# One 512-column mask product ahead of the transposed scores of each head, in place of two of 256 columns behind them

## The chip, the cores and the metric

The kernel runs on the 8 cores of one Trainium2 chip. Each core works on two of the 16 batches, with no traffic between cores. The metric is the device time of the slowest core, in microseconds (us).

## What is computed

A decoder layer in three parts, each with a residual: self-attention, masked cross-attention with 16 heads and rotary positions, and a mixture of eight experts with two chosen. The change touches the cross-attention alone, of which this is the core:

```python
query, key_ = apply_rope(query, cos, sin), apply_rope(key_, cos, sin)
scores = jnp.einsum('bhqd,bhkd->bhqk', query, key_) / jnp.sqrt(jnp.float32(DK))
scores = jnp.where(mask == 0, jnp.float32(-1000000000.0), scores)
attn = jax.nn.softmax(scores, axis=-1)
x = jnp.einsum('bhqk,bhkd->bhqd', attn, value)
```

with 256 queries, 256 keys, a head width of 16, and one mask of 256 by 256 for all heads and batches.

## The kernel before

The program writes out the order of every engine by hand and joins the engines with semaphores. After a first stretch (self-attention of both batches, keys, queries, the transposed mask) comes a loop of 42 steps over the 32 heads of a core (16 heads of each of two batches), and then the experts.

In the loop, TensorE (PE) makes the scores of each head twice. `scores(i)` at step i makes them with the queries on the partitions, in two products of 256 columns (L1433), in one of two banks of the accumulator memory, PSUM. VectorE (DVE) adds the mask and takes the row maxima (`head_max`, L1046). Every fourth step (`work("max", g)`, L1348) TensorE transposes the maxima of four heads, ScalarE (ACT) copies them (L755), and a DMA puts them into a row of the query operand, so that a later product subtracts them.

Eight steps later (`LAG`), `scoresT(i)` makes the scores of the same head with the keys on the partitions, in one of two other banks, `scoresT_ps[i % 2]`, of 128 partitions by 2 x 256 columns. For each half t of the keys it issues two products of 256 columns: keys times queries in the float32 format that takes one pass (`fp32r`, L1452, `start=True`), and then the identity in bfloat16 times the transposed mask `maskT[:, t]` (L1455, `start=False`), which adds the mask. The operand `kstack`/`qstack` is the same for both kinds of scores. Before its products, `scoresT(i)` waits that the maxima have landed (at every fourth head) and that the exponential of head i - 2, which reads the same bank, is done (`wait(pe, probs_ready, i - 1)`). The last product frees ScalarE to take the exponential over all 512 columns (L747).

At steps 13, 17, 21 and so on, `attend(g)` multiplies the probabilities of four heads with the values: 16 products (L1468), called the PV group below. At the first steps of the loop TensorE also runs products of 512 columns of ones in bfloat16 (`keep_warm`, L1291), whose result nobody reads. `DURING` puts further products between the steps: at step 31 the output projection of batch 0 (`wo`, L1250), whose result starts the gate of the experts.

A step therefore issues on TensorE, in this order: `scores(step)`, the filler products (first 12 steps), `scoresT(step - 8)`, then, where due, the transposed maxima, the PV group and the rest. A **block** below is what one `scoresT` issues.

Of the kernel before, what the change touches and what calls it, by code (L numbers as in the profile page):

```python
# [22 lines left out]
P = 128  # L23
# [22 lines left out]
STACK_END = (P - MROWS, P)  # L46
# [104 lines left out]
def wait(engine, semaphore, value):  # L151

    if value > 0:
        engine.wait_ge(semaphore, value)


def decoder_layer(nc, x, ctxT_in, mask, Wq, Wk, weights, w1, b1, w2, b2, cent, routes,
                  c_ident, c_onehot, c_cos, c_sin, out):
    with ExitStack() as stack:
        def sb(name, shape, dt=F32):  # L160
            return stack.enter_context(nc.sbuf_tensor(name, shape, dt))
# [5 lines left out]
        def bank(name):  # L167
            return stack.enter_context(nc.psum_tensor(name, [P, 2, 256], F32))
# [6 lines left out]
        scoresT_ps = [bank("scoresT0_ps"), bank("scoresT1_ps")]  # L175
# [5 lines left out]
        ident_b = sb("ident_b", [P, P], BF16)  # L181
# [20 lines left out]
        maskT = sb("maskT", [P, T, S], BF16)  # L202
# [35 lines left out]
        kstack = sb("kstack", [P, H, S], F32R)  # L238
        qstack = sb("qstack", [P, NB, H, S], F32R)
# [118 lines left out]
        def copied(engine, name, b):  # L358

            engine.wait_ge(work_copied[BANK[name, b]], TURN[name, b])  # L360
# [858 lines left out]
        def _(pe):  # L1219
            t_ = nc.tensor  # L1220
# [217 lines left out]
            def scoresT(i):  # L1438

                b, h = divmod(i, H)  # L1440
                g = i // GROUP
                if i % GROUP == 0:
                    pe.wait_ge(mrow_loaded[g % 2], 16 * (g // 2 + 1))
                if i == 0:
                    pe.wait_ge(loaded["minus"], 16 * NB)
                    copied(pe, "maskT", 0)
                    pe.wait_ge(ident_rounded, 1)
                if i < 2:
                    wait(pe, work_copied[2 + i], USES_BEFORE[2 + i])
                wait(pe, probs_ready, i - 1)  # L1450
                for t in range(T):
                    t_.matmul(scoresT_ps[i % 2][:, t], kstack[0:STACK_END[b], h, t * P:(t + 1) * P],  # L1452
                              qstack[0:STACK_END[b], b, h, :],
                              start=True, stop=False)
                    last = t_.matmul(scoresT_ps[i % 2][:, t], ident_b[:], maskT[:, t], start=False, stop=True)  # L1455
                last.then_inc(scoresT_ready, 1)

            def attend(g):
# [20 lines left out]
            for step in range(STEPS):  # L1479
                if step < HEADS:  # L1480
                    scores(step)
                if step < len(RAMP_WARM):
                    keep_warm(RAMP_WARM[step])
                if 0 <= step - LAG < HEADS:
                    scoresT(step - LAG)
                if step in MAX_STEP:
                    work("max", MAX_STEP[step])
                if step in PV_STEP:
                    attend(PV_STEP[step])
                for name, b in DURING.get(step, []):  # L1490
                    work(name, b)
                for k in range(AHEAD.get(step, 0)):
                    work(*AFTER[sum(n for s_, n in AHEAD.items() if s_ < step) + k])
# [74 lines left out]
```

## Time and profile before

| | us |
|---|---|
| median of three runs | 127.78 (127.46 to 128.33) |
| the profiled execution, device time | 126.76 |
| its span on the slowest core (core 4) | 124.8 |
| spans of the eight cores | 123.0 to 124.8 |
| PE busy | 111.8 |
| DVE busy | 86.4 |
| ACT busy | 67.2 |

The span runs from the first to the last instruction of a core; the device time is 2.0 us longer. A row of a timeline has the start of an instruction, its duration, its engine, its line, the tile that it writes and what it reads, and in brackets how long the engine was idle before it and what released it. Products overlap on TensorE: a product's duration goes from when it is issued until its last result, so what one product costs its engine is the distance between the **ends** (start plus duration) of two products that follow one another, not the duration. PEld is TensorE's weight load, the fixed operand of a product, which runs beside the products.

### The profile page before, as it was taken

The numbers are of one execution on the slowest core, as the hardware profiler recorded it, in microseconds if no ns is written. First come the engines' busy times: TensorE is split into PE (matmuls) and PEld (weight loads), VectorE is DVE, ScalarE is ACT, GpSimd is POOL, SyncE is SP. The second block draws the span as 40 slices with busy tenths as digits, with TensorE's granted clock in tenths as the row PEclk, the third lists the DMA queues.
The fourth block names the chain that finished last, engine by engine and source line by source line (L and its number), as shares of the span: only waits on it lengthen the run. The fifth ranks groups of instructions, "written<-read, shape, count | busy, mean of one in ns | idle before, by whom it ended". The sixth has DMA issues, their size and how long they took to land.

```text
span 124.8 us, 2589 instructions; the slowest of 8 cores (123.0 to 124.8 us)
## 1 busy us (share of the span) xinstructions
PE 111.8 (90%) x866; PEld 89.8 (72%) x866; DVE 86.4 (69%) x369; ACT 67.2 (54%) x136; POOL 62.4 (50%) x85
## 2 busy tenths in 40 slices
PE   7997989978789879999989999989974997999991
PEld 2356768968659558678758778667774997899991
DVE  0165747899878979959669687662379698465942
ACT  4006794261576572476786754576363781458810
POOL 8637999355995499873065000188042378400000
PEclk9999999999999999999999999999999999999999
DMA  1899990004499940044310310000400000000202
GB/s 35 229 269 300 314 270 22 0 3 126 125 147 143 159 66 0 7 126 159 94 51 0 119 55 1 0 1 5 168 3 0 0 5 0 0 0 24 66 0 84
DMA packets 8012, 9.91 MB, mean 79 GB/s; under 512 B 1152, under 2 KB 6496, under 8 KB 8000
## 3 DMA queue, kind: packets, MB, share of 16 engines
q1 hardware_dynamic: 7728, 9.49, 31.0%
q10 hardware_dynamic: 272, 0.26, 0.8%
q8 instruction: 7, 0.11, 0.4%
q14 instruction: 5, 0.04, 0.1%
HBM read 6.02 MB, written 0.52 MB: 52 GB/s over the span
## 4 chain that ended last, share of the span: by engine, by line
PE 41%; DVE 23%; issue 13%; DMA 9%; ACT 7%; POOL 5%; SPq 0%; DVEq 0%; POOLq 0%
DVE scores_ps L1046 7%; DMA probs<-in_Wq 6%; PE scores_ps L1417 5%; PE scoresT_ps L1234 5%; PE work_ps L1250 4%; DVE maxima L1046 4%; PE scoresT_ps L1250 4%; DMA raw_experts<-in_w 3%; PE work_ps L1225 3%; PE scoresT_ps L1417 2%; PE work_ps L1417 2%; PE scores_ps L1234 2%; DVE kept L1090 2%; POOL qstack L526 2%; PE pv_ps L1291 2%
## 5 line engine op out<-in xcount | busy, mean ns | idle before, releaser
L1046 DVE CUSTOM_DVE_ANT_0 scores_ps<-scores_ps,maskN 128x256 f32<-128x256 f32 x64 | 25.4, 450 | 5.8 <-issue 5.4
L747 ACT ACTIVATE probs<-scoresT_ps 128x512 f32<-128x512 f32 x32 | 18.8, 596 | 10.8 <-PE scoresT_ps L1455 9.7
L1452 PE MATMUL scoresT_ps<-qstack,kstack 79*128 79x256 f32 (+1 forms) x64 | 17.8, 341 | 0.4 <-ACT probs L747 0.3
L1455 PE MATMUL scoresT_ps<-maskT,ident_b 128*128 128x256 bf16 x64 | 16.9, 284 | 0.0
L1291 PE MATMUL pv_ps<-const-bfloat16-1.0 128*128 128x512 bf16 x46 | 15.1, 448 | 0.8 <-PEq L1558 0.8
L1433 PE MATMUL scores_ps<-kstack,qstack 79*128 79x256 f32 (+1 forms) x64 | 15.3, 322 | 0.3 <-issue 0.3
L495 POOL TENSOR_TENSOR rs<-var,power_c 128x2 f32<-128x2 f32 x6 | 4.2, 701 | 19.1 <-DVE var L912 19.1
L1452 PEld LDWEIGHTS scoresT_ps<-qstack,kstack 79*128 79x128 f32 (+1 forms) x64 | 12.5, 196 | 1.4 <-ACT probs L747 0.8
L1433 PEld LDWEIGHTS scores_ps<-kstack,qstack 79*128 79x128 f32 (+1 forms) x64 | 9.8, 191 | 3.2 <-issue 2.5
L1046 DVE DVE_READ_ACCUMULATOR2_ANT maxima<- 128x1 f32 x64 | 9.0, 140 | 0.0
L1468 PE MATMUL pv_ps<-probs,vals 128*32 128x256 f32 x128 | 8.6, 385 | 0.0
L900 DVE BATCH_NORM_STATS2 stats<-xr 128x6 f32<-128x256 f32 x12 | 4.5, 418 | 5.8 <-issue 5.7
L1291 PEld LDWEIGHTS pv_ps<-const-bfloat16-1.0 128*128 128x128 bf16 x46 | 4.3, 112 | 5.6 <-issue 4.0
L1455 PEld LDWEIGHTS scoresT_ps<-maskT,ident_b 128*128 128x128 bf16 x64 | 6.2, 97 | 2.9
L489 POOL MEMSET qstack<- 128x2048 f32 x4 | 7.2, 1811 | 0.5 <-DVE rows L935 0.5
L526 POOL TENSOR_TENSOR qstack<-raw_experts,qstack 128x1024 fp32r<-128x1024 f32 x2 | 4.7, 2367 | 4.9 <-DVE qstack L1117 4.9
L526 POOL TENSOR_TENSOR wT_lo<-probs,wT_hi 128x512 fp32r<-128x512 f32 x5 | 6.4, 1293 | 0.7 <-ACT wT_hi L665 0.7
L1225 PE MATMUL work_ps<-ident,rows 128*128 128x128 f32 x32 | 4.8, 279 | 1.9 <-issue 1.1
L526 POOL TENSOR_TENSOR kstack<-probs,kstack 128x512 fp32r<-128x512 f32 x3 | 3.8, 1292 | 5.2 <-ACT kstack L792 5.2
L1225 PEld LDWEIGHTS work_ps<-ident,rows 128*128 128x128 f32 x32 | 3.5, 141 | 3.5 <-issue 2.6
L526 POOL TENSOR_TENSOR rope<-rope 128x256 fp32r<-128x256 f32 x6 | 4.4, 732 | 3.1 <-ACT rope L684 2.1
L1417 PE MATMUL work_ps<-qstack,kstack 128*128 128x256 f32 x24 | 5.3, 286 | 0.0
(299 smaller groups left out, 317.8 us busy)
## 6 DMA issues: line engine op xcount, KB each, us to landing
raw_experts<-in_w SPq DMA_DIRECT2D x4, 512.0 KB, 4.1
kstack<-rope SPq DMA_DIRECT2D x12, 128.0 KB, 4.8
probs<-in_weights SPq DMA_DIRECT2D x5, 256.0 KB, 7.9
qstack<-probs SPq DMA_DIRECT2D x6, 128.0 KB, 4.1
qstack<-rope SPq DMA_DIRECT2D x6, 128.0 KB, 3.2
xr<-in_x SPq DMA_DIRECT2D x2, 256.0 KB, 6.3
vals<-in_ctxT SPq DMA_DIRECT2D x2, 256.0 KB, 8.1
out_dram<-xr SPq DMA_DIRECT2D x4, 128.0 KB, 1.7
```

The costliest lines, as they stand in the source:

```text
L526: return g.tensor_tensor(dst, src, hi.bitcast(F32), ALU.subtract)
L747: a.activation(probs[:, i % NPROBS], scoresT_ps[i % 2][:], ACT.Exp, scale=INV_SQRT_DK).then_inc(probs_ready, 1)
L1046: last = v.tensor_tensor_reduce(ps, ps, maskN[:, t], 1.0, LOWEST, ALU.add, ALU.max, maxima[:, b, t, h:h + 1])
L1225: last = t_.transpose(dst[:, c, t * P:(t + 1) * P], src[:, t, c * P:(c + 1) * P], ident[:])
L1234: last = t_.matmul(dst, left, right, start=i == 0, stop=i == len(terms) - 1)
L1250: last = t_.matmul(dst[:, m], left[l][:, c, m * P:(m + 1) * P], right[r][:, c, :], start=(l, r, m, c) == (0, 0, 0, 0), stop=(l, r) == low ...
L1291: t_.matmul(pv_ps[:].rearrange("p a b -> p (a b)"), nc.const_aps.tensor(1.0, [P, P], BF16), nc.const_aps.tensor(1.0, [P, 2 * S], BF16), st ...
L1417: last = t_.matmul(W(f"out{t}", b)[:, 0], gated[b][part][:, e, t * P:(t + 1) * P], w[:, e, :], start=False, stop=(e, part) == SUMS[-1])
L1433: last = t_.matmul(scores_ps[i % 2][:, t], qstack[0:STACK_END[b], b, h, t * P:(t + 1) * P], kstack[0:STACK_END[b], h, :], start=True, stop ...
L1452: t_.matmul(scoresT_ps[i % 2][:, t], kstack[0:STACK_END[b], h, t * P:(t + 1) * P], qstack[0:STACK_END[b], b, h, :], start=True, stop=False)
L1455: last = t_.matmul(scoresT_ps[i % 2][:, t], ident_b[:], maskT[:, t], start=False, stop=True)
L1468: last = t_.matmul(pv_ps[VW * j:VW * j + VW, g % 2], vals[b][:, t, h0 + j, :], probs[:, (GROUP * g + j) % NPROBS, t], start=t == 0, stop=t ...
```

## The change

In `scoresT` the two mask products go, and one takes their place at the head of the block: it covers all 512 columns of the bank and opens the accumulation (`start=True`). The two products of keys and queries come behind it and add to it (`start=False`). The semaphore for ScalarE moves to the last of these. The waits ahead of the block stay as they are.

```diff
-                for t in range(T):
-                    t_.matmul(scoresT_ps[i % 2][:, t], kstack[0:STACK_END[b], h, t * P:(t + 1) * P],
-                              qstack[0:STACK_END[b], b, h, :],
-                              start=True, stop=False)
-                    last = t_.matmul(scoresT_ps[i % 2][:, t], ident_b[:], maskT[:, t], start=False, stop=True)
+                t_.matmul(scoresT_ps[i % 2][:].rearrange("p t s -> p (t s)"), ident_b[:],
+                          maskT[:].rearrange("p t s -> p (t s)"), start=True, stop=True, skip_group_check=True)
+                for t in range(T):
+                    last = t_.matmul(scoresT_ps[i % 2][:, t], kstack[0:STACK_END[b], h, t * P:(t + 1) * P],
+                                     qstack[0:STACK_END[b], b, h, :],
+                                     start=False, stop=True, skip_group_check=True)
```

On TensorE in a step with the transposed maxima and a PV group behind it, the queue before holds this (names as in the program; `ident_b` is the bfloat16 identity):

```order
L1433 MATMUL scores_ps<-kstack,qstack 128x256 x2
L1452 MATMUL scoresT_ps<-qstack,kstack 128x256
L1455 MATMUL scoresT_ps<-maskT,ident_b 128x256
L1452 MATMUL scoresT_ps<-qstack,kstack 128x256
L1455 MATMUL scoresT_ps<-maskT,ident_b 128x256
L1348 MATMUL work_ps<-ident,maxima 4x128 x2
L1433 MATMUL scores_ps<-kstack,qstack 128x256 x2
```

The same place in the changed kernel, with the PV group (now L1469) at its end:

```order
L1433 MATMUL scores_ps<-kstack,qstack 128x256 x2
L1451 MATMUL scoresT_ps<-maskT,ident_b 128x512
L1454 MATMUL scoresT_ps<-qstack,kstack 128x256 x2
L1348 MATMUL work_ps<-ident,maxima 4x128 x2
L1433 MATMUL scores_ps<-kstack,qstack 128x256 x2
L1451 MATMUL scoresT_ps<-maskT,ident_b 128x512
L1454 MATMUL scoresT_ps<-qstack,kstack 128x256 x2
L1469 MATMUL pv_ps<-probs,vals 32x256 x8
```

Each block goes from four products to three, with the same 1024 columns in all; nothing else changes its place, and the queues of the other engines hold what they held.

In the first steps of the loop, a filler product of 512 columns stands between the scores and the block. Before:

```order
L1433 MATMUL scores_ps<-kstack,qstack 128x256 x2
L1291 MATMUL pv_ps<-const-bfloat16-1.0 128x512
L1452 MATMUL scoresT_ps<-qstack,kstack 128x256
L1455 MATMUL scoresT_ps<-maskT,ident_b 128x256
L1452 MATMUL scoresT_ps<-qstack,kstack 128x256
L1455 MATMUL scoresT_ps<-maskT,ident_b 128x256
```

And now:

```order
L1433 MATMUL scores_ps<-kstack,qstack 128x256 x2
L1291 MATMUL pv_ps<-const-bfloat16-1.0 128x512
L1451 MATMUL scoresT_ps<-maskT,ident_b 128x512
L1454 MATMUL scoresT_ps<-qstack,kstack 128x256 x2
```

Here the mask product follows another bfloat16 product.

## Rows read from the trace of the kernel before

**Rows 1.** The page: busy time of each engine, its share of the span, instructions.

```profile
PE 111.8 (90%) x866; PEld 89.8 (72%) x866; DVE 86.4 (69%) x369; ACT 67.2 (54%) x136; POOL 62.4 (50%) x85
```

**Rows 2.** Mask products (L1455) by stretch: stretch, length, PE busy, PEld busy, clock, DMA.

```profile
48.30:77.10 28.80, 12.70 (x48) 4.65 (x48) 1.00 0.22 66
77.10:87.20 10.10, 4.15 (x16) 1.54 (x16) 1.00 0.01 2
```

**Rows 3.** Timeline of PE, one step and the PV group.

```profile
66.60 0.47 PE L1433 MATMUL scores_ps<-kstack,qstack 128*128 128x256 f32 x2
66.91 0.28 PE L1452 MATMUL scoresT_ps<-qstack,kstack 128*128 128x256 f32 x1
67.03 0.28 PE L1455 MATMUL scoresT_ps<-maskT,ident_b 128*128 128x256 bf16 x1
67.07 0.36 PE L1452 MATMUL scoresT_ps<-qstack,kstack 128*128 128x256 f32 x1
67.28 0.28 PE L1455 MATMUL scoresT_ps<-maskT,ident_b 128*128 128x256 bf16 x1
...
68.43 1.07 PE L1468 MATMUL pv_ps<-probs,vals 128*32 128x256 f32 x16
69.43 0.50 PE L1433 MATMUL scores_ps<-kstack,qstack 128*128 128x256 f32 x2
```

**Rows 4.** Timeline of PE, bfloat16 products of 512 columns among the others.

```profile
49.49 0.61 PE L1291 MATMUL pv_ps<-const-bfloat16-1.0 128*128 128x512 bf16 x2
...
50.63 0.51 PE L1433 MATMUL scores_ps<-kstack,qstack 79*128 79x256 f32 x2
50.97 0.39 PE L1291 MATMUL pv_ps<-const-bfloat16-1.0 128*128 128x512 bf16 x1
51.01 0.47 PE L1452 MATMUL scoresT_ps<-qstack,kstack 79*128 79x256 f32 x1
...
51.61 0.48 PE L1433 MATMUL scores_ps<-kstack,qstack 79*128 79x256 f32 x2
51.93 0.39 PE L1291 MATMUL pv_ps<-const-bfloat16-1.0 128*128 128x512 bf16 x1
```

**Rows 5.** Timeline of PE, first and last of five fp32r products in a row.

```profile
95.52 0.28 PE L1234 MATMUL work_ps<-third_lo,w1s_hi 128*128 128x256 f32 x1
...
96.00 0.28 PE L1234 MATMUL work_ps<-third_hi,w1s_lo 128*128 128x256 f32 x1
```

**Rows 6.** Timeline, both engines: where DVE waits for PE, and PE for DVE.

```profile
63.00 0.38 PE L1348 MATMUL work_ps<-ident,maxima 128*4 128x128 f32 x2 [0.32 <-DVE maxima L1046]
...
65.59 0.43 DVE L1046 CUSTOM_DVE_ANT_0 scores_ps<-scores_ps,maskN 128x256 f32<-128x256 f32 x1 [1.06 <-issue]
...
66.31 0.14 DVE L1046 DVE_READ_ACCUMULATOR2_ANT maxima<- 128x1 f32 x1
...
66.48 0.28 PE L1455 MATMUL scoresT_ps<-maskT,ident_b 128*128 128x256 bf16 x1
```

**Rows 7.** Timeline, the one block before the projection that waited for ScalarE.

```profile
52.40 0.19 PEld L1452 LDWEIGHTS scoresT_ps<-qstack,kstack 79*128 79x128 f32 x1 [0.38 <-ACT probs L747]
52.41 0.39 PE L1452 MATMUL scoresT_ps<-qstack,kstack 79*128 79x256 f32 x1
...
52.63 0.29 PE L1455 MATMUL scoresT_ps<-maskT,ident_b 128*128 128x256 bf16 x1
```

**Rows 8.** The chain that ended last: start, length, work.

```profile
72.53 0.43 DVE rows L1057
...
77.09 1.45 PE work_ps L1250 x12
...
87.13 4.10 DMA raw_experts<-in_w
...
91.95 2.48 DVE kept L1090 x4
```

**Rows 9.** Timeline of PE, where it waits for the gates.

```profile
95.17 0.40 PE L1378 MATMUL work_ps<-ident,gates 128*96 128x128 f32 x2 [2.31 <-DVE gates L1098]
```

**Rows 10.** Timelines of POOL, the same instruction on core 4 and on core 0.

```profile
82.83 0.85 POOL L513 TENSOR_TENSOR nw<-three_c,nw 128x2 f32<-128x2 f32 x1
...
82.81 0.25 POOL L513 TENSOR_TENSOR nw<-three_c,nw 128x2 f32<-128x2 f32 x1
83.14 0.52 POOL L514 TENSOR_TENSOR rstd<-nw 128x2 f32<-128x2 f32 x1
```

## The prediction

> **What bounds the kernel now.** I read the page first: TensorE is busy 111.8 of 124.8 us [rows 1], so time taken from it may count. Then the granted clock: in the loop it is 1.00, the upper level of 2.4 GHz, and it stays so [rows 2], so no term of the clock enters. The mask products show how many blocks there are: 48 products, so 24 blocks, before 77.1 us, and 16, so 8 blocks, after it [rows 2].
>
> Next the chain that ended last. At 72.53 it runs on DVE, then on PE to the output projection at 77.09, and from there it leaves the loop: through DVE and GpSimd (POOL) to the load of expert weights at 87.13, its rounding and the gate at 91.95 [rows 8]. TensorE meanwhile runs ahead and then waits 2.31 us for the gates [rows 9]. So what is saved in the 8 blocks after 77.09 makes this wait longer and is worth nothing; only what brings the projection at 77.09 forward reaches the end.
>
> Before 77.09 I read PE and DVE side by side, since each paces the other for part of every four steps. After a PV group DVE has waited 1.06 us for fresh scores [rows 6]: PE paces. But then DVE needs longer for a head than PE for a step. Its maxima of the first head end at 66.31 + 0.14 = 66.45. The block before the third pair of scores ends at 66.48 + 0.28 = 66.76 [rows 6], and that pair ends at 66.60 + 0.47 = 67.07 [rows 3]. Two products back to back take 0.24 (below), so 0.07 of the 0.31 was a wait for DVE. From there PE is dense again through two blocks, the maxima, and the PV group to the next first scores. Thus of the four blocks of a regular round two lie on the path (the two before the PV group), and two only lengthen that wait.
>
> **The change, part by part.** *The price of a block now.* Ends [rows 3]: scores 67.07, then 67.19, 67.31, 67.43, 67.56. The block costs 0.49 us for its four products, 0.12 to 0.13 each.
>
> *The price of the new block.* A bfloat16 product of 512 columns behind fp32r scores is in the trace, as a filler. Scores end at 50.63 + 0.51 = 51.14, the filler at 50.97 + 0.39 = 51.36: 0.22; and the other, 51.61 + 0.48 = 52.09 and 51.93 + 0.39 = 52.32: 0.23 [rows 4]. I take 0.23, since the rows are rounded to 0.01 and the other fillers behind scores lie there too. The fp32r product behind the filler ends at 51.01 + 0.47 = 51.48, that is 0.12 later [rows 4]. The second one follows an fp32r product: in the row of five, four steps take 96.00 - 95.52 = 0.48, so 0.12 each [rows 5], though each loads new weights. The new block costs 0.23 + 0.12 + 0.12 = 0.47. **Saving: 0.02 us a block.** Bounds: behind another bfloat16 product the 512 columns cost 0.22 (two fillers take 0.61 for one of 0.39 [rows 4]), so 0.03 a block; and 0.01 if the mask product costs 0.24. That the fp32r products now add to the bank instead of opening it I take at nothing: most of those in that row of five add as well.
>
> A rule of the Trainium skill (TensorE: Matmul & The Clock Gate, Back-to-back issue gap) gives a warm product N / 2.4 ns plus 2.5: 109 ns at 256 columns, 216 at 512. By it the block goes from 437 to 434 ns, and eleven blocks save 0.03 us. The trace agrees for 512 columns (0.22 to 0.23) and not for 256 (0.12 to 0.13), which is why the sum below is larger.
>
> *The block that starts after a wait.* At 52.40 the weight load follows a wait of 0.38 us for ScalarE; its product ends at 52.80 and the first mask product at 52.92 [rows 7], so 0.52 from the load to there. With the mask first, the wait is followed by a bfloat16 load of 4.65/48 = 0.10 us [rows 2] against 0.19 [rows 7], and a product of 512 columns. Alone after a wait this isn't in the trace; a filler takes 0.39 from issue to result [rows 4], so between 0.39 and 0.39 + 0.10 = 0.49. In place of fp32r, mask, fp32r, mask (0.52 + 0.24 = 0.76) come 0.39 to 0.49 and two times 0.12: 0.63 to 0.73. It saves 0.03 to 0.13; I take 0.05, nearer to the ordinary block, as part of the load was overlapped before too.
>
> *Where it counts.* From this block on PE is dense until the first PV group: three blocks on the path, the first of them this one. Then two rounds are regular (2 + 2 blocks). In two rounds DVE has extra work (the centroids before 63.00, where PE waits for the maxima [rows 6], and the attention rows at 72.53 [rows 8]), and PE paces only through the last block: 1 + 1. After the second of these come two more before 77.09. The three blocks before 52.40 count for nothing: ScalarE's own order set that wait. Sum: 3 + 4 + 2 + 2 = 11 blocks, 10 x 0.02 + 0.05 = **0.25 us**. Against the profiled execution: span 124.8 to 124.55, device time 126.76 to 126.5. The median of runs lies 1.02 above that execution, and I take the difference over: 127.78 - 0.25 = **127.5**. Bounds: 11 x 0.01 = 0.1 to 10 x 0.03 + 0.13 = 0.43.
>
> *Edits at nothing.* The semaphore for ScalarE moves to an fp32r product, at the block's end as before; the exponential starts 0.02 earlier and has slack, as the PV group comes two steps later. No DMA or queue moves. Weight loads fall by 32, on a path that runs beside the products; were that cover gone, a load of 0.19 would show, which is the first rival.
>
> **The rivals.** (1) *A weight load comes out into the open; slower.* Before, the second fp32r product of a block was loaded (0.19) behind a mask product with a load of 0.10. Now it is loaded behind another fp32r product, and four of these follow one another: two of the block, two scores. If the second of the block waited for the whole load, it would cost 0.19 instead of 0.12, and the block 0.54, so 0.05 more than now. PE would then pace everywhere: the 0.07 of stall in a round is used up by the first two blocks, and some 20 of the 24 blocks count, 1.0 us: 128.8. It decides (over 1%) from 0.06 a block. Against it: such products go at 0.12 one after another [rows 5]. The same place would be hit if adding right behind the mask product cost something; before, mask products added 0.12 behind their neighbour without harm [rows 3].
>
> (2) *DVE takes all of it; no change, 127.8.* For: half the blocks are lost so already. Against: 1.06 us in which DVE waits [rows 6].
>
> (3) *All 24 blocks count.* Then 23 x 0.02 + 0.05 = 0.51: 127.3. Against: the stalls [rows 6].
>
> (4) *A collision in the gate.* On core 4 a small instruction of POOL takes 0.85 us where on core 0 it takes 0.25 and the next takes 0.52 [rows 10]; core 4's whole run of them ends 0.3 later, and it is the slowest core. A shift by nanoseconds can remove or move it: 0.3 either way, so 127.2 or 127.8. And the gate at 91.95 takes 2.48 us on the path [rows 8], most of it one tiny instruction that runs beside a POOL subtraction of weights. If the shift pulled them apart, some 2 us would go: 125.5. Against: both wait for the same rounding, which doesn't move against them.
>
> **How the numbers follow.** Chances: the forecast 0.51, rival (1) 0.10 (0.06 of it over 1%, the rest 128 to 129), rival (2) 0.15, rival (3) 0.11, the small collision 0.09, the gate pulled apart 0.04. Medians of three runs of this kernel spread by 0.4 to 0.5 either way, which is more than the sum; so the range takes the rivals within it, 126.9 to 128.3, and leaves out the far ends of (1) and (4), and some of the spread. About 1% (1.3 us) is what a measurement of this kernel tells from no change: faster 0.05, within 1% 0.89, slower 0.06.
>
> **What would show it.** In the profile after: ends in a block at 0.23, 0.12, 0.12 behind the scores (right), or 0.19 at the second fp32r product (rival 1). The wait for the third scores of a regular round grows from 0.07 to 0.11, and DVE's wait after a PV group shrinks by some 0.04. The projection starts some 0.25 earlier measured from the first block; the PE's wait for the gates stays near 2.3 or grows by the eight late blocks, up to 0.16. The prediction is wrong if the block isn't shorter by 0.01 to 0.03, if the projection doesn't come forward, or if the small collision changes more than the blocks do.

## The result and the profile after

| | before | after |
|---|---|---|
| median of four runs | 127.97 us (127.46 to 128.33) | 129.38 us (128.64 to 130.14) |
| ratio | | 1.014 (95%: 1.0085 to 1.0195) |
| profiled execution, its span | 126.76, 124.8 (core 4) | 130.14, 128.1 (core 1) |

The change made the kernel slower by 1.4%, where 127.5 us and "within 1%" had been forecast. A ratio, here and below, leaves out executions in which one half of the chip ran at a lower clock and those more than 1.5% above the kernel's fastest; the counts of cores with a fallen clock leave out only the former. The page of the profile after, its row of busy time and three rows of its 40 slices:

```profile
PE 113.2 (88%) x834; PEld 91.8 (72%) x834; DVE 86.3 (67%) x369; ACT 67.3 (53%) x136; POOL 62.3 (49%) x85
...
PE   7997979969789699999899999799809997999991
...
PEclk9999999999999999999999999999985599999999
...
DMA  2999992004899900324401300004000000000202
```

TensorE has 32 products fewer [rows 1] and is busy 1.4 us longer. The clock row says why: in three slices after three quarters of the span the granted clock is below full speed. Before, that row of the page was full in all 40 slices:

```profile
PEclk9999999999999999999999999999999999999999
```

The mean clock after the change, by core:

```profile
core: us from the first to the last instruction, mean granted TensorE clock
core 0: 125.1 us, clock 0.986
core 1: 128.1 us, clock 0.973
core 2: 125.4 us, clock 0.986
...
core 7: 124.6 us, clock 0.985
```

All eight cores have lost some clock; before, seven stood at 1.000 and one at 0.998, with spans of 123.0 to 124.8.

**Did the block do what was forecast?** Timeline of TensorE on core 1, the third step of a regular round, behind the last products of the second (start, duration, engine, line):

```profile
65.73 0.59 PE L1454 MATMUL scoresT_ps<-qstack,kstack 79*128 79x256 f32 x2
66.20 0.47 PE L1433 MATMUL scores_ps<-kstack,qstack 128*128 128x256 f32 x2
66.52 0.39 PE L1451 MATMUL scoresT_ps<-maskT,ident_b 128*128 128x512 bf16 x1
66.56 0.58 PE L1454 MATMUL scoresT_ps<-qstack,kstack 128*128 128x256 f32 x2
```

Read the ends: scores 66.67, mask 66.91, the two fp32r products 67.14. The block costs 0.47 for 0.49 [rows 3], 0.23 or 0.24 for the mask and 0.23 or 0.24 for the pair. From the end of the block before (66.32) to the scores (66.67) there are 0.35 in place of 0.31, so the stall for DVE has grown from 0.07 to 0.11. And from the first scores of the loop to the output projection it takes 40.52 us in place of 40.81, a median over eight cores that spread by 0.3 in all. The forecast was 0.25; it is 0.29.

**Where it went.** The chain that ended last, core 1 (start, length, work), beside [rows 8]:

```profile
76.58 1.45 PE work_ps L1250 x12
...
84.25 2.35 POOL qstack L526
...
86.62 5.59 DMA raw_experts<-in_w
...
92.24 0.69 DVE qstack L1117
92.93 2.46 DVE kept L1090 x4
```

The projection is 0.51 us earlier (0.36 of it because this core's loop began at 35.75 us and the other's at 36.11, which is not the change's doing), so is the issue of the load of expert weights (86.62 for 87.13), and then this load takes 5.59 us where it took 4.10. TensorE waits for what comes of it. Its timeline:

```profile
91.97 0.28 PE L1234 MATMUL work_ps<-third_hi,w1s_lo 128*128 128x256 f32 x1
96.14 0.63 PE L1378 MATMUL work_ps<-ident,gates 128*96 128x128 f32 x2 [3.88 <-DVE gates L1098]
96.42 0.56 PE L1234 MATMUL work_ps<-third_hi,w1s_hi 128*128 128x256 f32 x1
96.78 0.41 PE L1234 MATMUL work_ps<-third_lo,w1s_hi 128*128 128x256 f32 x1
97.00 0.41 PE L1234 MATMUL work_ps<-third_hi,w1s_lo 128*128 128x256 f32 x1
97.21 0.41 PE L1234 MATMUL work_ps<-third_hi,w1s_hi 128*128 128x256 f32 x1
```

3.88 us of waiting in place of 2.31 [rows 9], and behind it the products follow one another at 0.21 where they went at 0.12 [rows 5]. By stretch (length, then busy time of PE and PEld, ..., clock, DMA):

```profile
90.00:95.00 5.00, 2.25 (x20) 2.04 (x18) 2.76 (x4) 1.85 (x3) 1.99 (x1) 1.00 0.03 8
95.20:102.00 6.80, 5.87 (x28) 5.89 (x29) 4.19 (x13) 3.54 (x8) 1.29 (x2) 0.50 0.00 0
102.00:105.00 3.00, 3.00 (x27) 3.00 (x27) 1.87 (x10) 1.30 (x4) 1.40 (x2) 0.99 0.00 0
```

The granted clock was 0.50 (the 1.2 GHz level) for 6.8 us, from just before the wait ended. The difference of the spans, 128.1 - 124.8 = 3.3 us, is then told in two parts. TensorE takes up work at 96.14 in place of 95.17, 0.97 later (the load's 1.49 more, less 0.51 for the earlier issue). From there to the end it needs 31.96 in place of 29.63, 2.33 more, and all this work is as before.

### The profile page after: what moved, and what is told of

Read it like the earlier page. It is cut to its first block, busy times and chain, and to the rows that moved or that the text cites. A ratio compares the mean times of both kernels' runs of the same rounds, so it can differ in the third digit from the quotient of the medians.

```text
span 128.1 us, 2525 instructions; the slowest of 8 cores (124.6 to 128.1 us)
## 1 busy us (share of the span) xinstructions
PE 113.2 (88%) x834; PEld 91.8 (72%) x834; DVE 86.3 (67%) x369; ACT 67.3 (53%) x136; POOL 62.3 (49%) x85
## 4 chain that ended last, share of the span: by engine, by line
PE 47%; DVE 22%; issue 13%; ACT 7%; POOL 5%; DMA 4%; DVEq 0%; POOLq 0%
PE pv_ps L1291 8%; DVE scores_ps L1046 7%; PE scoresT_ps L1234 5%; PE scores_ps L1417 5%; DMA raw_experts<-in_w 4%; PE scoresT_ps L1250 4%; PE work_ps L1250 4%; DVE maxima L1046 4%; PE work_ps L1225 3%; PE scoresT_ps L1417 2%; PE work_ps L1417 2%; PE scores_ps L1234 2%; PE work_ps L1234 2%; DVE kept L1090 2%; POOL qstack L526 2%
## 5 line engine op out<-in xcount | busy, mean ns | idle before, releaser
L1454 PE MATMUL scoresT_ps<-qstack,kstack 79*128 79x256 f32 (+1 forms) x64 | 18.6, 375 | 0.0
L1433 PE MATMUL scores_ps<-kstack,qstack 79*128 79x256 f32 (+1 forms) x64 | 14.6, 312 | 0.2
L1451 PE MATMUL scoresT_ps<-maskT,ident_b 128*128 128x512 bf16 x32 | 12.4, 388 | 0.4 <-ACT probs L747 0.3
L1469 PE MATMUL pv_ps<-probs,vals 128*32 128x256 f32 x128 | 8.6, 385 | 0.0
L526 POOL TENSOR_TENSOR qstack<-raw_experts,qstack 128x1024 fp32r<-128x1024 f32 x2 | 4.7, 2363 | 6.4 <-DVE qstack L1117 6.4
L1225 PE MATMUL work_ps<-ident,rows 128*128 128x128 f32 x32 | 5.3, 296 | 2.1 <-issue 1.4
L526 POOL TENSOR_TENSOR kstack<-probs,kstack 128x512 fp32r<-128x512 f32 x3 | 3.8, 1290 | 6.3 <-ACT kstack L792 6.3
L526 POOL TENSOR_TENSOR wT_lo<-probs,wT_hi 128x512 fp32r<-128x512 f32 x5 | 6.4, 1291 | 0.6 <-ACT wT_hi L665 0.5
L526 POOL TENSOR_TENSOR rope<-rope 128x256 fp32r<-128x256 f32 x6 | 4.4, 731 | 3.1 <-ACT rope L684 2.1
L526 POOL TENSOR_TENSOR w1s_lo<-raw_experts,w1s_hi 128x1024 fp32r<-128x1024 f32 x2 | 4.8, 2383 | 0.9 <-ACT w1s_hi L673 0.9
```

Source lines behind the costliest of these rows:

```text
L526: return g.tensor_tensor(dst, src, hi.bitcast(F32), ALU.subtract)
L1225: last = t_.transpose(dst[:, c, t * P:(t + 1) * P], src[:, t, c * P:(c + 1) * P], ident[:])
L1433: last = t_.matmul(scores_ps[i % 2][:, t], qstack[0:STACK_END[b], b, h, t * P:(t + 1) * P], kstack[0:STACK_END[b], h, :], start=True, stop ...
L1451: t_.matmul(scoresT_ps[i % 2][:].rearrange("p t s -> p (t s)"), ident_b[:], maskT[:].rearrange("p t s -> p (t s)"), start=True, stop=True, ...
L1454: last = t_.matmul(scoresT_ps[i % 2][:, t], kstack[0:STACK_END[b], h, t * P:(t + 1) * P], qstack[0:STACK_END[b], b, h, :], start=False, st ...
L1469: last = t_.matmul(pv_ps[VW * j:VW * j + VW, g % 2], vals[b][:, t, h0 + j, :], probs[:, (GROUP * g + j) % NPROBS, t], start=t == 0, stop=t ...
```

## What the experiments had to tell apart

Two things were new against the forecast, and neither is in the diff: a slower load and a clock that falls. My theory after the first look was a chain: the projection and the late blocks end earlier, the wait for the gates gets longer, and a long wait brings the clock down. Its rivals: the new order of products does something to the clock by itself; or the two are chance and not of this change. The load had no explanation yet. Four figures are read from each run below: the ratio to the kernel before on the same chip; how many of its cores, counted over its timed executions, had a mean granted clock below 0.992; and, as means over the eight cores of its profile, the **load** (from the end of POOL's split at L526 to DVE's rounding at L1117) and the **wait** (of L1378). For the kernel before the last three are 196 of 840 (23%), 3.74 us and 1.74 us; for the changed kernel 30 of 32, 4.62 and 2.75.

## Experiments on the wait

All kernels here compute the whole output; fillers and padding write where nobody reads. **The changed kernel again** (`after_again`).

> The changed kernel again, in more rounds. Theory A (the clock falls because TensorE's wait for the gates has grown: 1.5 to 2.3 us by core before, 2.3 to 3.9 in the changed kernel): a mean clock under 0.99 on most cores again, and 1.0 to 1.5% slower. Theory B (the slow expert-weight load, 5.6 us in place of 4.1 on the slowest core, was an accident of one execution and drew the clock with it): the mean clock is 1.00 in most executions and the time is within 0.5% of before.

1.0095 (1.0056 to 1.0134); 51 of 64 cores with a fallen clock; load 4.49, wait 2.59. So it is no chance.

**A cover over the wait in the changed kernel** (`cover_after`): seven fillers of 512 columns ahead of the transposed gates.

```diff
             for name, b in AFTER[sum(AHEAD.values()):]:
+                if (name, b) == ("gatesT", 0):
+                    keep_warm(7)
```

> The changed kernel with 7 products of 512 columns of ones (7 x 0.22 = 1.5 us) on TensorE ahead of the transposed gates of batch 0, inside its wait. Theory A: the clock stays at 1.00 through that stretch on nearly all cores, and the time falls to 0.2 us under before, about 127.6 (ratio 0.997 to 1.000). Rival (the new order of products costs time by itself, or the load of weights is slower through it): the clock makes no difference to the end, and the ratio stays at 1.01 or more.

0.9994 (0.9958 to 1.0031), 127.25 us. Only 6 of 96 cores fell; the load stays long (4.61), the rest of the wait is 1.17. With the same blocks and the same load, but TensorE busy in the wait, 1.0 to 1.5% is gone: the fall hangs on the wait, not on the order of the products.

**The same cover in the kernel before** (`cover_before`).

> The kernel before with the same 7 products of ones ahead of the gates of batch 0. Theory A (the wait lets the clock fall, in the kernel before too, on about 2 cores in 10, and one such core sets the time): nearly no falls, and 0.2 to 0.5% faster than before, so that the changed kernel with cover is faster than this one by about 0.3 us. Rival (the falls of the kernel before have another cause): clock and time as before.

0.9915 (0.9881 to 0.9948), 126.76 us, 0 of 48 cores fallen, load 3.80, wait 0.28. So the kernel before had been paying as well: in 99 of 105 executions one to four of its eight cores fell, and the slowest core is the time. Only 6 executions had no fallen core; these took 126.0 to 126.9 us, where the median over all is 127.9. The profiled one of [rows 8, 9] was such a one. Under cover on both sides the medians put the change at 127.25 - 126.76 = 0.49 us, near what the load and the projection give: 4.61 - 3.80 - 0.29 = 0.52. The ratios put it at 0.8%, or 1.0 us, with intervals of about 0.35% each: in 4 of the 12 executions of the changed kernel under cover a core still fell, and these took 128.4 to 129.0 us. The size of this rest is therefore known only roughly.

**The kernel before again** (`before_again`).

> The kernel before once more, for a second profile. In the first, the last load of expert weights took 3.3 to 4.2 us by core (mean 3.7) and TensorE waited 1.5 to 2.3 us for the gates; in every profile with a new block the load took 4.5 to 4.8 on the mean. If that is the spread of executions (accident), this profile has 4.5 or so too and a wait of 2.5; if the new block slows the load, it has 3.7 again. Clock below full on about 2 cores in 10, ratio 1.000.

0.9991 (0.9949 to 1.0033); 26 of 96; load 3.46, wait 1.49.

## Experiments on the parts of the change

**The new block for the last 8 heads alone** (`late_only`), then **for the first 24 alone** (`early_only`, with `if i < 24:`).

```diff
-                for t in range(T):
+                if i >= 24:
+                    t_.matmul(scoresT_ps[i % 2][:].rearrange("p t s -> p (t s)"), ident_b[:],
...
+                else:
+                    for t in range(T):
```

> The new block only for heads 24 to 31, which TensorE computes after the output projection has started; heads 0 to 23 keep the old block. Theory A: TensorE runs ahead by 8 x 0.02 = 0.16 us more, the gates come no earlier, so its wait grows by 0.16 (to 1.7 to 2.5 us); no gain, and the clock falls on the cores with the longest waits: ratio 1.000 to 1.010. Rival (the wait has nothing to do with it): ratio 1.000, clock 1.00.

1.0105 (1.0068 to 1.0143); 32 of 48 cores; load 4.83, wait 2.90. The projection is where it was (40.81). This I had taken as worth nothing, and it costs 1%, most of it through the longer load.

> The new block only for heads 0 to 23, those before the output projection. The projection comes 0.25 us earlier as in the changed kernel, and the wait for the gates is as before (1.5 to 2.3 us) unless the load of weights is slower. Theory A in its plain form: clock 1.00 on nearly all cores, ratio 0.998. If the wait grows through the load of weights (all 8 cores closer in step), the clock falls here too and the ratio is about 1.01.

1.0045 (1.002 to 1.007); 69 of 96; load 4.71, wait 2.65; the projection 0.28 earlier (40.53). Early blocks bring the gain, and yet the load is long here too, and in both halves alone. What the halves have in common is fewer products.

**The order alone** (`order_alone`): mask first, still two products of 256.

```diff
-                    t_.matmul(scoresT_ps[i % 2][:, t], kstack[0:STACK_END[b], h, t * P:(t + 1) * P],
-                              qstack[0:STACK_END[b], b, h, :],
-                              start=True, stop=False)
-                    last = t_.matmul(scoresT_ps[i % 2][:, t], ident_b[:], maskT[:, t], start=False, stop=True)
+                    t_.matmul(scoresT_ps[i % 2][:, t], ident_b[:], maskT[:, t], start=t == 0, stop=False,
+                              skip_group_check=True)
+                for t in range(T):
+                    last = t_.matmul(scoresT_ps[i % 2][:, t], kstack[0:STACK_END[b], h, t * P:(t + 1) * P],
+                                     qstack[0:STACK_END[b], b, h, :],
+                                     start=False, stop=True, skip_group_check=True)
```

> The mask ahead of the scores, but in two products of 256 columns: the order changed, no product saved. By the ends in the traces the block should cost 0.24 (0.13 + 0.11) + 0.12 + 0.12 = 0.48, so 0.01 less than before (one change of type in place of two). Theory A: a third of the shift of the changed kernel and falls on 3 to 6 cores in 10, ratio 1.002 to 1.006. Rival (nothing but the merged product brings the fall): as before, 2 in 10, ratio 1.000.

1.0027 (1.0002 to 1.0052); 49 of 96; load 3.98, wait 2.14. Timeline of TensorE of this kernel, core 1:

```profile
66.71 0.47 PE L1433 MATMUL scores_ps<-kstack,qstack 128*128 128x256 f32 x2
67.02 0.39 PE L1452 MATMUL scoresT_ps<-maskT,ident_b 128*128 128x256 bf16 x2
67.17 0.48 PE L1455 MATMUL scoresT_ps<-qstack,kstack 128*128 128x256 f32 x2
```

Ends 67.18, 67.41, 67.65: 0.47, as cheap as the merged block, and the projection comes as early (40.53). I had expected 0.48. The 0.02 come from no longer alternating between fp32r and bfloat16, not from the single product. With 32 products more than the changed kernel, the long load is mostly gone (3.98 for 4.62).

**The merge alone** (`merge_behind`): one product of 512, behind the pair.

```diff
-                              start=True, stop=False)
-                    last = t_.matmul(scoresT_ps[i % 2][:, t], ident_b[:], maskT[:, t], start=False, stop=True)
+                              start=t == 0, stop=False, skip_group_check=True)
+                last = t_.matmul(scoresT_ps[i % 2][:].rearrange("p t s -> p (t s)"), ident_b[:],
+                                 maskT[:].rearrange("p t s -> p (t s)"), start=False, stop=True, skip_group_check=True)
```

> One mask product of 512 columns, behind the two score products: merged, order kept. The block costs 0.12 + 0.12 + 0.23 = 0.47 as in the changed kernel. Theory A: the same falls (7 to 9 cores in 10) and the same 1.0%. Rival (the new order does it): as before, 1.000.

1.0096 (1.0042 to 1.0149); 67 of 96; load 4.45, wait 2.59; projection 0.36 earlier. Fewer products with the old order cost what the change costs. So the number of products is what the kernels with a long load have in common. How can it act on a load?

## The load of weights and the code of TensorE

The profile's list of DMA queues has, beside the data, queues of the kind "instruction", which I take to bring the engines' code. q8 brings packets of 16 KB. In the kernel before, TensorE's products and weight loads together are 1822 records in a core's trace; packets of q8 come seven times in the span, close to one for 256 of them; with 96 or 128 products more, below, they come eight times; and adding or taking products moves them. From this I read q8 as TensorE's code; no record names the engine. The page of the kernel before has them so (queue, kind: packets, MB, share of the time of the 16 DMA engines):

```profile
q8 instruction: 7, 0.11, 0.4%
```

On core 4 one of the seven starts at 85.9 us and has ended before the load is issued at 87.13. The DMA view (the same columns) during the load, kernel before, core 4 (window 87.13 to 91.24):

```profile
DMA packets 145, 0.53 MB, mean 130 GB/s; under 512 B 16, under 2 KB 16, under 8 KB 144
...
q1 hardware_dynamic: 144, 0.52, 37.7%
q14 instruction: 1, 0.01, 0.5%
```

Changed kernel, core 1 (window 86.62 to 92.22):

```profile
DMA packets 146, 0.55 MB, mean 98 GB/s; under 512 B 16, under 2 KB 16, under 8 KB 144
...
q1 hardware_dynamic: 144, 0.52, 26.5%
q8 instruction: 1, 0.02, 1.3%
q14 instruction: 1, 0.01, 0.7%
```

The same 144 packets of the load, and their own time is the same (0.377 x 16 x 4.11 = 24.8 us, 0.265 x 16 x 5.60 = 23.7 us). New is one code packet. It takes 0.013 x 16 x 5.6 = 1.2 us of one of the 16 DMA engines, where a packet of the load takes 0.16. Before, this packet came at 83.4 to 85.9 us on the eight cores, and the load was issued at 85.8 to 87.3; with 64 records fewer ahead of it (32 products and their weight loads) it comes at 86.4 to 88.7, inside the load on all eight.

Why one packet makes a load 1 us longer is seen in the single packets at the end of that load (start, duration and end in us, queue, bytes; those that started after 90.2, and what they hang on):

```
88.729 +1.128 = 89.857 q8 16384
89.843 +0.485 = 90.328 q1 4096
90.301 +0.512 = 90.813 q1 4096
90.809 +0.159 = 90.968 q1 4096
90.965 +0.160 = 91.125 q1 4096
91.121 +0.167 = 91.288 q1 4096
91.285 +0.159 = 91.444 q1 4096
91.440 +0.159 = 91.599 q1 4096
91.595 +0.159 = 91.754 q1 4096

89.396 +0.622 = 90.018 q14 8192
90.015 +0.447 = 90.462 q1 4096
90.453 +0.418 = 90.871 q1 4096
90.867 +0.167 = 91.034 q1 4096
```

The records don't name the engine; but each packet starts 0.003 to 0.03 us before the one above it ends, and no other data packet of the load runs after 90.14. I read it as two engines that were held up by code, the one of q8 with eight packets of the load still to carry. The load is done when its last engine is. Over all 18 profiles (144 cores), the last packet of the load hangs in this way on a q8 packet on 26 cores, on a q14 packet (8 KB, of the same kind; whose code it is, no run shows) on 42, on neither on 76; from issue to the last packet these loads took 4.45, 3.93 and 3.31 us. Where packets of both queues could have been the one ahead, the choice is open; another choice gives 30 and 38 cores, with 4.40 and 3.92 us. For the kernel before, two profiles, it is 0, 1 and 15 cores; for the changed kernel 6, 6 and 4.

A rule of the Trainium skill bears on this (Runtime: NRT & Kernel Launch, Instruction fetch mechanics): the sequencer fetches its code itself by DMA, in blocks of 16 KiB or 256 instructions, and crossing a block is mostly hidden. The trace agrees with the block, 16384 bytes for some 256 records. It is hidden for TensorE itself, whose products follow one another through it in these traces; what it costs is the 0.8 us by which a load of data ends later (4.64 us on the 66 cores with a q8 packet in it, 3.81 on the 78 others).

If this is right, tiny products at the start must move the packet and with it the load, in either kernel. `pad(n)` puts n products of 32 columns ahead of everything; some of the 21 fillers that stand there are taken away, so that the start lasts as long.

```diff
-WARM = {"warm0": 21, "warm1": 2, "warm2": 1, "warm3": 3}
+WARM = {"warm0": 14, "warm1": 2, "warm2": 1, "warm3": 3}
...
+            def pad(n):
+                for _ in range(n):
+                    t_.matmul(pv_ps[0:32, 0, 0:32], nc.const_aps.tensor(1.0, [P, 32], BF16),
+                              nc.const_aps.tensor(1.0, [P, 32], BF16), start=True, stop=True)
...
+            pad(39)
```

**The changed kernel with its 32 products given back** (`pad_after`; 39 tiny, 7 fillers fewer):

> The changed kernel with as many products in TensorE's queue ahead of the loop as the kernel before has in all: 39 tiny ones (32 columns, nobody reads them) and 14 fillers in place of 21 fillers, so 32 products more. In the traces so far queue q8 (kind: instruction) moves a packet of 16 KB at 83.3 to 85.9 us in the kernel before, ahead of the load of the last expert weights (issued at 85.3 to 87.3), which then takes 3.5 to 3.7 us on the mean; with any merged block the packet comes at 86 to 89, inside the load, which takes 4.5 to 4.8. Theory C (the packet carries TensorE's code, comes at a count of its instructions, and holds up the load; the longer load lengthens the wait and the clock falls): the packet is back ahead of the load, the load is at 3.7, the wait at 1.9, falls on 2 to 4 cores in 10, ratio 0.997 to 1.002. Rival (the load is slow for another reason of the new block): load 4.6, 8 cores in 10, 1.01.

1.0014 (0.9973 to 1.0056); 44 of 112; load 4.28, wait 2.35. Part of the way, but the packet was still inside the load on 6 of 8 cores: the packets follow the whole stream, and equal counts did not put it back where it had been.

**The same with the cover** (`pad_cover_after`):

> The changed kernel with the padding and with the 7 fillers in the wait. If the parts add up, the load takes 3.7 us, no clock falls, and the 0.33 us that the new blocks bring ahead of the projection are seen: 0.3 us under the kernel before with cover (ratio 0.9915), so 0.988 to 0.990. If the gain ahead of the projection isn't real: 0.9915.

0.9886 (0.9831 to 0.9941), 126.94 us; 2 of 48 fallen; load 3.93, wait 0.52; packet inside on 1 of 8. The ratio rests on four of six executions; in each of the other two one core fell, and they took 128.9 and 129.3 us.

**The late blocks alone, with their 8 products given back** (`pad_late`, `pad(8)`):

> The kernel with the new block for heads 24 to 31 alone, and 8 tiny products at the start, which give TensorE's queue its old length. Theory C: packet of q8 ahead of the load, load 3.7 us, falls on about 3 cores in 10 against 7 in 10 without the padding, ratio 1.000 to 1.002 against 1.0105. Rival: as without padding.

1.0123 (1.0074 to 1.0172); 30 of 48; load 4.58. A miss: the packet left the load on 4 cores only, and on 6 of 8 the load ended behind a packet of q14.

**The kernel before with 8 products fewer** (`fewer_before`; 10 fillers and three float32 products for 21, as it was meant):

```diff
-WARM = {"warm0": 21, "warm1": 2, "warm2": 1, "warm3": 3}
+WARM = {"warm0": 10, "warm1": 2, "warm2": 1, "warm3": 3}
...
+            for _ in range(3):
+                t_.matmul(pv_ps[:].rearrange("p a b -> p (a b)"), nc.const_aps.tensor(1.0, [P, P], F32),
+                          nc.const_aps.tensor(1.0, [P, 2 * S], F32), start=True, stop=True)
```

> The kernel before, with nothing changed in the loop, but 8 products fewer at the start (3 fillers in float32, some 0.85 us each, stand for 11 in bfloat16). Theory C: the packet of q8 comes inside the load, as with the late blocks alone; the load takes 4.5 us or more, the wait grows to 2.5, and the kernel before becomes as slow as the changed one without any change to its blocks: falls on 6 to 8 cores in 10, ratio 1.005 to 1.01. Rival: nothing moves, 2 in 10, 1.000.

0.9984 (0.9937 to 1.003); 24 of 88; load 3.71. A miss as well. In the trace the three float32 products are six, of some 0.9 us each, so TensorE's queue is only 5 products shorter (1812 records for 1822) and not 8. The packet came 0.3 us later on average than in the first profile of the kernel before (0.8 than in the second) and stayed ahead of the load, so this tells nothing against or for.

After these the count had to be moved by more. **The kernel before with 96 products more** (`before_plus96`; 101 tiny, 5 fillers fewer), which brings the next packet into the load, and **with 128 more** (`before_plus128`; 135 tiny, 7 fewer), which by the theory is a whole packet and must leave things as they were:

> The kernel before with all its blocks, and 96 products more at the start (101 tiny ones and 16 fillers in place of 21 fillers), which is 192 records of TensorE, and against a period of 256 the same as 64 fewer. Theory C: the packet of q8 comes some 64 records later, inside the load, as in the changed kernel; load 4.4 to 4.8 us in place of 3.5 to 3.7, wait 2.4 to 2.8, falls on 6 to 9 cores in 10, ratio 1.006 to 1.012, with no block changed. Rival (something in the new blocks slows the load): load 3.6, 2 in 10, 1.000.

1.0139 (1.0103 to 1.0174), 129.92 us; 27 of 40, three of them for twice as long; load 4.96, wait 2.91; packet inside on 8 of 8. From the first scores of the loop to the projection it takes 40.83 us for 40.81, so the padding costs nothing there. The DMA view of the load on its core 5 (window 87.03 to 92.53), and two rows of its page:

```profile
q1 hardware_dynamic: 144, 0.52, 29.8%
q8 instruction: 1, 0.02, 2.3%
q14 instruction: 1, 0.01, 0.8%
```

```profile
span 128.3 us, 2781 instructions; the slowest of 8 cores (124.2 to 128.3 us)
...
PEclk9999999999999999999999999999985599999999
```

> The control of the padding: the kernel before with 128 products more at the start (135 tiny, 14 fillers), 256 records, a whole period. Theory C: packet ahead of the load as before, load 3.6, falls 2 in 10, ratio 1.000. If padding as such slows the load: as before_plus96.

0.9986 (0.9919 to 1.0054); 24 of 96; load 3.58, wait 1.52; packet inside on none. This ratio rests on 4 of 12 executions; the medians of all executions on this chip, 128.19 here, 129.92 with 96 more and 127.91 for the kernel before, say the same (1.002 and 1.016). The DMA view of the load on its core 3 (window 87.75 to 91.42), with no q8:

```profile
q1 hardware_dynamic: 144, 0.52, 41.8%
q14 instruction: 1, 0.01, 0.5%
```

These two settle the step from the packet to the time. No block of either is touched, and the kernel before with the packet in the load is as slow as the changed kernel (1.0139 and 1.014), with the same clock row; 32 products further it is itself again.

**The changed kernel with 64 products more** (67 tiny, 3 fillers fewer), the packet far from the load, without the cover (`after_plus64`) and with it (`after_plus64_cover`).

> The changed kernel with 64 products more at the start (67 tiny, 18 fillers), 128 records: the packet of q8 comes 64 records earlier than in the kernel before, well ahead of the load. Theory C: load 3.6 to 3.8 us, wait 1.9, falls on 2 to 4 cores in 10, ratio 0.998 to 1.002 (against 1.0095 without padding). Rival: load 4.5, 8 in 10, 1.01.

1.0034 (1.0007 to 1.006); 39 of 104; load 3.83, wait 1.88; packet inside on none. From 1.4 or 1.0% down to 0.3%. What is left may be the late blocks: the wait is 0.1 to 0.4 longer than in the kernel before's profiles (1.74 and 1.49), and more cores fall (38% for 23%); no run shows this apart.

> The same with the 7 fillers in the wait for the gates. Theory A and C together: no falls, load 3.7, and the 0.33 us ahead of the projection in the time: ratio 0.987 to 0.990, under the kernel before with cover (0.9915) and under both kernels. If only the cover counts: 0.9915.

0.9932 (0.9905 to 0.9959), 126.98 us; 1 of 96; load 3.89, wait 0.38.

## What the fall of the clock costs

In the 14 profiles without a cover (112 cores), the clock fell at this place on 56. These had waited 2.69 us on average (1.54 to 3.88), the 56 others 1.87 (0.98 to 3.28). From the transposed gates to the end of the program the 56 cores at full clock need 29.63 us (29.56 to 29.83), 52 with one stretch of 3.4 us at half clock 30.89 (30.46 to 31.26), and 4 with 6.8 us 31.92. So one stretch costs 1.26 us and a double one 2.29. In the four profiles with a cover none of 32 cores fell.

By the Trainium skill (TensorE: Matmul & The Clock Gate, Why this matters for your kernels), an engine left idle between bursts of products falls back to the lower level, so a nest of loops should leave it no long gaps. The trace agrees, with the 3.88 us on the slowest core; and it shows such a fall behind much shorter waits too, down to 1.54 us.

Put together, a core of the changed kernel has 0.29 less up to the projection, 0.88 more in the load (4.62 - 3.74) and 1.26 more behind it: 1.85 us if its clock had not fallen before. Over the median of the kernel before the runs show 1.4 us. That is less, since there too the slowest core is mostly a fallen one. What is left of the rise I take to be the load, and that now nearly all cores fall, some with the double stretch; no run takes these two apart.

## Why the prediction was wrong, step by step

- **The block: right.** 0.49 to 0.47, with 0.23 and two times 0.12. Rival (1), an exposed weight load, is out: the pair costs 0.23 or 0.24.
- **Half of the blocks count: right.** The stall for the third scores went from 0.07 to 0.11 as written, and the projection comes 0.29 earlier for a forecast of 0.25. Rival (2) (DVE takes all) and rival (3) (0.51) are out. The reason for the saving was only half right: the single product of 512 had been priced from the fillers, but `order_alone` has the same 0.47 without it.
- **"No DMA or queue moves": wrong.** This step failed first. No DMA of the program moved, but 32 products and 32 weight loads fewer moved the q8 packet from 84.8 to 87.5 us on average, into the load of expert weights: 3.74 to 4.62 on average, 4.10 to 5.59 on the slowest core. The term stood at nothing; it is 0.9 us.
- **"No term of the clock enters": wrong.** It had been read from stretches at 1.00 that end at 87.20 [rows 2], and the wait of 2.31 us in [rows 9] had been taken as harmless, since that core's clock held behind it. In other executions of the same kernel it falls. The term is 1.26 us for a core that falls.
- **The saving in the late blocks "is worth nothing": wrong, if by little.** It makes the wait longer, by 0.16 us (the products ahead of the wait end 16.00 us after the projection before, 15.84 after), and a longer wait isn't free. How much this alone costs no run shows apart: `late_only` (1.0105) has the code packet in the load as well, and `after_plus64` (1.0034), without it, has a load of 3.83 for 3.74.
- **Rival (4), the collision in POOL: no part.** The small instruction takes 0.85 us on core 1 after as on core 4 before [rows 10], and the gate 2.46 for 2.48.

The range ended at 128.3; every rival in it was a price of the blocks or a place in the chain of before, and none was a thing that the chain doesn't show.

## What stays open

Where a code packet falls was moved reliably only in large steps. Eight or 32 tiny products did not shift it as their count says (`pad_late`, `pad_after`), `late_only` moved it by some 3 us with only 8 products fewer, and why the cores of one execution have it 2.5 us apart was not tried. Whether a packet of q14 ends a load differs by kernel: 6 of 8 cores in `order_alone`, none in `before`, though it comes 2 to 4 us after the issue in all of them. I have no cause for that, and so none for the 51% of fallen cores of `order_alone`. The gain of 0.29 us was seen in the traces but not in the times: with cover, 0.9886 and 0.9932 for the new block lie on both sides of 0.9915 for the old one, and the medians (126.94 and 126.98 us for 126.76) show no gain. Where the clock falls in the few executions that lose it under a cover, no profile shows.

## What to carry to other kernels

A change in the number of TensorE's products moved its code packets here; where a load on the critical path is near one, look in the DMA queues' rows whether it falls into the load before and after. A wait of TensorE ahead of dense work, like this one of 1.5 to 3.9 us, is a price and not slack, as the granted clock may fall behind it on some cores of some executions: look at the clock of every core in several executions, and fill such a wait with products that nobody reads (here 0.85% for seven of them, more than the change itself could bring). Work saved ahead of such a wait lengthens it (here by 0.16 us).

## What the runs showed of the hardware

- A code packet of 16 KB took 0.9 to 2.1 us, and loads of 512 KB with one in them ended about 0.8 us later (4.64 us on 66 cores with a q8 packet in it, 3.81 on 78 without).
- Two bfloat16 products of 256 columns in a row cost 0.23, like one of 512; alternating with fp32r products each step costs 0.12 to 0.13, so that four products take 0.49 for 0.47.
- The granted clock fell behind waits of 1.54 to 3.88 us and held behind others of up to 3.28 us: the length of the wait makes it likelier but doesn't decide it.
